# Groups of 384 edges in the message stage, one PSUM buffer each for turning and combining, and buffers lent from finished stages

## The edit

A message group is now KM = 3 chunks: 65 groups of three and one of a single chunk, 66 in all. `pturn` and `comb` have one PSUM buffer each instead of two, so TensorE's turn and combine of group g wait for ScalarE's copy of group g-1 instead of g-2; `yt` and `scale2p` share one PSUM tensor. `xdst` becomes a table with one long row per partition. Three of the four `sums` buffers, both `turned` and `st2` lie in buffers that earlier stages have done with (`zrows`, `w1f`, `usum`, `qsum`). The rings keep their numbers of buffers (4, and 6 for the gathered rows), now of three chunks. The final sweep's first loads are issued in the last 24 groups (one pair per 4) instead of the last 36 (one per 6).

```diff
+KM = 3
...
+        s.NM = -(-s.C // KM)
...
-    xdst = nc.dram_tensor("xdst", (NG, 128, K * D), f32).ap()
+    xdst = nc.dram_tensor("xdst", (128, C * D), f32).ap()
...
-                    sp.dma_start(xdst[bass.ds(g, 1)].rearrange("a p r -> (a p) r"),
+                    sp.dma_start(xdst[:, bass.ds(g * (K * D), K * D)],
                                  xs[slot][:, :, :].rearrange("p k d -> p (k d)")).then_inc(xs_stored[slot], 16)
...
-        st2 = sb("st2", [128, 4, D], f32, ph)
-        rx = [sb(f"rx{s}", [128, K, D], f32, ph) for s in range(ERING)]
-        ru = [sb(f"ru{s}", [128, K, D], f32, ph) for s in range(URING)]
-        msg = [sb(f"msg{s}", [128, K, D], f32, ph) for s in range(ERING)]
-        sums = [sb(f"msums{s}", [128, K, D], f32, ph) for s in range(ERING)]
-        turned = [sb(f"turned{s}", [128, KD, K * 128], f32, ph) for s in range(2)]
-        sel = [[sb(f"msel{s}_{k}", [128, (k + 1) * 128], f32, ph) for k in range(K)] for s in range(ERING)]
+        st2 = zrows[:, 0:4 * D].rearrange("p (j d) -> p j d", j=4)
+        rx = [sb(f"rx{s}", [128, KM, D], f32, ph) for s in range(ERING)]
+        ru = [sb(f"ru{s}", [128, KM, D], f32, ph) for s in range(URING)]
+        msg = [sb(f"msg{s}", [128, KM, D], f32, ph) for s in range(ERING)]
+        lent = (zrows[:, 0:KM * D], zrows[:, KM * D:2 * KM * D], w1f[:, :, :].rearrange("p k n -> p (k n)")[:, 0:KM * D])
+        sums = [t.rearrange("p (k d) -> p k d", k=KM) for t in lent]
+        sums += [sb(f"msums{s}", [128, KM, D], f32, ph) for s in range(len(lent), ERING)]
+        turned = [t[:, :, :].rearrange("p g d -> p (g d)")[:, 0:KD * KM * 128].rearrange("p (h j) -> p h j", h=KD)
+                  for t in (usum, qsum)]
+        sel = [[sb(f"msel{s}_{k}", [128, (k + 1) * 128], f32, ph) for k in range(KM)] for s in range(ERING)]
         scnt = sb("scnt", [128, C], f32, ph)
         tsrc = sb("tsrc", [128, C], i32, ph)
-        diag = [sb(f"mdiag{s}", [128, K, 128], f32, ph) for s in range(2)]
-        stat = sb("mstat", [128, K, 6], f32, ph)
-        mv = sb("mmv", [128, K, 2], f32, ph)
-        mrs = sb("mrs", [128, 4, K], f32, ph)
+        diag = [sb(f"mdiag{s}", [128, KM, 128], f32, ph) for s in range(2)]
+        stat = sb("mstat", [128, KM, 6], f32, ph)
+        mv = sb("mmv", [128, KM, 2], f32, ph)
+        mrs = sb("mrs", [128, 4, KM], f32, ph)
         keyrow = [ps(f"mkeyrow{s}", 512, ph) for s in range(2)]
-        pturn = [ps(f"pturn{s}", KD * K * 128, ph) for s in range(2)]
-        comb = [ps(f"mcomb{s}", K * D, ph) for s in range(2)]
-        scale2p = ps("scale2p", D, ph)
-        yt = ps("yt", K * D, ph)
+        pturn = ps("pturn", 1024, ph)
+        comb = ps("mcomb", 1024, ph)
+        ytall = ps("yt", 1024, ph)
+        scale2p = ytall[:, KM * D:(KM + 1) * D]
+        NM = sh.NM
+
+        def cols_of(g):
+
+            return min(KM, C - g * KM)
+
+        def gathered_upto(g):
+
+            return (g // URING) * (16 * KM) + 16 * cols_of(g)
+
+        def added_upto(g):
+
+            return min(g * KM, C) * 16
...
-                    sp.dma_start(rx[g % ERING][:, :, :].rearrange("p k d -> p (k d)"),
-                                 xdst[bass.ds(g, 1)].rearrange("a p r -> (a p) r")).then_inc(mx_loaded[g % ERING], 16)
-
-                first = NG - 6 * EBUF
-                for g in range(NG):
+                    sp.dma_start(rx[g % ERING][:, 0:cols_of(g), :].rearrange("p k d -> p (k d)"),
+                                 xdst[:, g * KM * D:(g * KM + cols_of(g)) * D]).then_inc(mx_loaded[g % ERING], 16)
+
+                first = NM - 4 * EBUF
+                for g in range(NM):
                     load(g)
-                    if g >= first and (g - first) % 6 == 0:
-                        load_u(sp, (g - first) // 6, (g - first) // 6)
-                        load_x(sp, (g - first) // 6, (g - first) // 6)
+                    if g >= first and (g - first) % 4 == 0:
+                        load_u(sp, (g - first) // 4, (g - first) // 4)
+                        load_x(sp, (g - first) // 4, (g - first) // 4)
 
...
             @block.gpsimd
             def _(pool):
                 def gather(g):
                     after(pool, m_a, g - URING + 1)
                     pool.sem_inc(pool_passed, 1)
-                    for k in range(K):
-                        c = g * K + k
+                    for k in range(cols_of(g)):
+                        c = g * KM + k
                         pool.indirect_dma_start(ru[g % URING][:, k, :], None, ubuf,
                                                 IOA(ap=gdst[:, c:c + 1], axis=0)).then_inc(mu_gathered[g % URING], 16)
 
                 def add(g):
                     pool.wait_ge(m_sums, g + 1)
                     pool.wait_ge(m_target, g + 1)
-                    after(pool, m_added, g * (16 * K))
+                    after(pool, m_added, added_upto(g))
                     pool.sem_inc(pool_passed, 1)
-                    for k in range(K):
-                        c = g * K + k
+                    for k in range(cols_of(g)):
+                        c = g * KM + k
                         pool.indirect_dma_start(agg2, IOA(ap=tsrc[:, c:c + 1], axis=0), sums[g % ERING][:, k, :], None,
                                                 compute_op=ALU.add).then_inc(m_added, 16)
 
                 for g in range(URING):
                     gather(g)
-                for g in range(NG):
+                for g in range(NM):
                     add(g)
-                    if g + URING < NG:
+                    if g + URING < NM:
                         gather(g + URING)
-                pool.wait_ge(m_added, NG * 16 * K)
+                pool.wait_ge(m_added, added_upto(NM))
 
...
-                    dve.wait_ge(mu_gathered[us], (g // URING + 1) * (16 * K))
-                    nc.vector.tensor_tensor(yv, ru[us][:, :, :], sc, ALU.mult).then_inc(m_a, 1)
+                    dve.wait_ge(mu_gathered[us], gathered_upto(g))
+                    nc.vector.tensor_tensor(yv, ru[us][:, 0:n, :], sc, ALU.mult).then_inc(m_a, 1)
                     between()
                     between()
+                    if n < KM:
+                        between()
...
                 def turn(g):
                     act.wait_ge(m_pt, g + 1)
                     after(act, m_comb, g - 1)
-                    nc.scalar.copy(turned[g % 2][:, :, :],
-                                   pturn[g % 2][:, :].rearrange("p (h j) -> p h j", h=KD)).then_inc(m_turned, 1)
+                    n = cols_of(g) * 128
+                    nc.scalar.copy(turned[g % 2][:, :, 0:n],
+                                   pturn[:, 0:KD * KM * 128].rearrange("p (h j) -> p h j", h=KD)[:, :, 0:n]).then_inc(m_turned, 1)
 
                 def evacuate(g):
                     act.wait_ge(m_comb, g + 1)
-                    after(act, m_added, (g - ERING + 1) * (16 * K))
-                    nc.scalar.copy(sums[g % ERING][:, :, :], comb[g % 2][:, :].rearrange("p (k d) -> p k d", k=K)).then_inc(m_sums, 1)
+                    if g >= ERING:
+                        act.wait_ge(m_added, added_upto(g - ERING + 1))
+                    nc.scalar.copy(sums[g % ERING][:, 0:cols_of(g), :],
+                                   comb[:, 0:cols_of(g) * D].rearrange("p (k d) -> p k d", k=cols_of(g))).then_inc(m_sums, 1)
 
...
-                    after(pe, m_turned, g - 1)
+                    after(pe, m_turned, g)
                     for h in range(KD):
-                        for k in range(K):
-                            for j in range(k, K):
-                                o = h * K * 128 + k * 128
-                                last = nc.tensor.matmul(pturn[g % 2][:, o:o + 128], msg[slot][:, j, h * 128:(h + 1) * 128],
-                                                        sel[slot][j][:, k * 128:(k + 1) * 128], start=(j == k), stop=(j == K - 1))
+                        for k in range(cols_of(g)):
+                            for j in range(k, cols_of(g)):
+                                o = h * KM * 128 + k * 128
+                                last = nc.tensor.matmul(pturn[:, o:o + 128], msg[slot][:, j, h * 128:(h + 1) * 128],
+                                                        sel[slot][j][:, k * 128:(k + 1) * 128], start=(j == k), stop=(j == cols_of(g) - 1))
                     last.then_inc(m_pt, 1)
 
                 def combine(g):
 
                     pe.wait_ge(m_turned, g + 1)
-                    after(pe, m_sums, g - 1)
-                    for k in range(K):
+                    after(pe, m_sums, g)
+                    for k in range(cols_of(g)):
                         for h in range(KD):
-                            last = nc.tensor.matmul(comb[g % 2][:, k * D:(k + 1) * D], turned[g % 2][:, h, k * 128:(k + 1) * 128],
+                            last = nc.tensor.matmul(comb[:, k * D:(k + 1) * D], turned[g % 2][:, h, k * 128:(k + 1) * 128],
```

(69 more changed lines are left out.)

## The computation

```python
agg = segment_sum(x[src], dst, N)
t   = relu(batchnorm(((1 + eps) * x + agg) @ W1 + b1))
u   = t @ W2 + b2 + x
y   = layernorm(x + relu(batchnorm(u)))
support = einsum('nd,od->no', y, L1_W)
out = layernorm(y + segment_sum(edge_weight[:, None] * support[dst], src, N))
```

## The kernel as it stood

| | before |
|---|---|
| median of 3 runs | 5343.04 us (5337.77 to 5345.56) |
| profiled execution, its own time | 5348.15 us |
| its span | 5346.5 us |
| busy in the span | PE 4145.4, VectorE 3804.1, ScalarE 3079.1, GpSimd 2516.9 us |
| first gather of the message stage | 3558.5 us |
| last gather of it, last add issued | 4232.8 us, 4268.9 us |
| busy in the message stage, 4000 to 4100 us | PE 63.45, DVE 57.50, ACT 40.83, POOL 72.31 us |

### Profiler output for the unedited kernel

How to read it: one execution, slowest core, us unless ns; L and a number is a source line. 1 busy time by engine, 2 the same in 40 slices (tenths; PEclk the granted TensorE clock), 3 DMA queues, 4 the chain that set the end, 5 groups by cost and what they waited for, 6 DMA issues and landing times. The chain is left out here.

```text
span 5346.5 us, 85559 instructions
## 1 busy us (share of the span) xinstructions
PE 4145.4 (78%) x27432; PEld 3085.5 (58%) x27432; DVE 3804.1 (71%) x6200; ACT 3079.1 (58%) x5451; POOL 2516.9 (47%) x1580
## 2 busy tenths in 40 slices
PE   7864448887999999999999999976666555555554
PEld 5653334444677777777777777755555455455553
DVE  2221119997778777778777777766655489999998
ACT  1211014443666666666666666644443389999999
POOL 3378860000566666666666666657777600000000
PEclk9977669998999999999999999988888877777775
DMA  9965669996555555555555555536666589999997
GB/s 396 419 150 78 97 110 407 410 410 270 217 206 209 211 211 212 210 206 208 212 212 212 207 207 208 208 110 118 118 132 158 111 332 397 393 397 394 394 398 266
DMA packets 342649, 1312.76 MB, mean 246 GB/s; under 512 B 46066, under 2 KB 98034, under 8 KB 267194
## 3 DMA queue, kind: packets, MB, share of 16 engines
q1 hardware_dynamic: 198358, 873.99, 43.1%
q0 software_dynamic: 98752, 230.92, 19.0%
q10 hardware_dynamic: 45428, 206.53, 9.5%
HBM read 821.77 MB, written 489.49 MB: 245 GB/s over the span
## 5 line engine op out<-in xcount | busy, mean ns | idle before, releaser
L803 DVE TENSOR_TENSOR tl<-tf,th 128x512 f16<-128x512 f32 (+1 forms) x784 | 1054.8, 1401 | 266.1 <-ACT th L758 266.1
L848 POOL TENSOR_TENSOR usum<-usum,ub 128x1024 f32<-128x1024 f32 x196 | 644.1, 3286 | 667.5 <-DVE ub L816 667.4
L729 PE MATMUL pc<-w2h,th 128*128 128x256 f16 x3136 | 854.8, 273 | 1.4 <-DVE ub L816 1.4
L730 PE MATMUL pc<-w2l,th 128*128 128x256 f16 x3136 | 854.8, 273 | 0.0
L731 PE MATMUL pc<-w2h,tl 128*128 128x256 f16 x3136 | 854.8, 273 | 0.0
L1274 PE MATMUL wr<-ident,wt 128*128 128x128 f32 x1568 | 317.6, 369 | 437.3 <-ACT wt L1298 437.3
L770 ACT ACTIVATE sq<-ub 128x1024 f32<-128x1024 f32 x196 | 207.2, 1057 | 778.1 <-DVE ub L816 778.1
L755 ACT ACTIVATE tf<-pt,bias,scale 128x512 f32<-128x512 f32 (+1 forms) x784 | 612.7, 781 | 9.2 <-PE pt L719 9.1
L758 ACT ACTIVATE th<-pt,bias,scale 128x512 f16<-128x512 f32 (+1 forms) x784 | 616.6, 786 | 0.0
L851 POOL TENSOR_TENSOR qsum<-qsum,sq 128x1024 f32<-128x1024 f32 x196 | 548.9, 2801 | 0.0
L419 PE MATMUL comb<-rows_x,sel 128*128 128x256 f32 x1568 | 377.4, 405 | 208.9 <-DMA rows_x<-in_x,gsrc 208.9
(11 more groups left out here) (183 smaller groups left out, 9542.3 us busy)
## 6 DMA issues: line engine op xcount, KB each, us to landing
agg<-zrows SPq DMA_DIRECT2D x198, 1024.0 KB, 10.8
xb<-in_x SPq DMA_DIRECT2D x195, 512.0 KB, 9.5
ab<-agg SPq DMA_DIRECT2D x195, 512.0 KB, 8.8
xc<-in_x SPq DMA_DIRECT2D x195, 512.0 KB, 4.9
ac<-agg SPq DMA_DIRECT2D x195, 512.0 KB, 5.9
ubuf<-ub ACTq DMA_DIRECT2D x195, 512.0 KB, 5.1
un<-ubuf SPq DMA_DIRECT2D x97, 1024.0 KB, 9.3
xn<-in_x SPq DMA_DIRECT2D x97, 1024.0 KB, 7.4
```

The costliest lines, as they stand in the source:

```text
L729: nc.tensor.matmul(o, th[s][:, k, c], w2h[:, k, :], start=(k == 0), stop=False)
L730: nc.tensor.matmul(o, th[s][:, k, c], w2l[:, k, :], start=False, stop=False)
L803: nc.vector.tensor_tensor(tl[s][:, m, 0:n], tf[:, m, 0:n], th[s][:, m, 0:n], ALU.subtract).then_inc(tl_ready, 1)
L848: nc.gpsimd.tensor_tensor(usum[0:P], usum[0:P], ub[s][0:P], ALU.add).then_inc(usum_done, 1)
```

## On the chip

Change in run time: -0.74%.

The kernel after the change takes 5302.9 us, median of 4 runs (5302.11 to 5304.83), against 5343.82 us before (4 runs, 5337.77 to 5345.56). The ratio is 0.9926, 95% interval 0.9909 to 0.9943: 0.74% faster, some 41 us. The profiled executions have spans of 5300.6 us and 5346.5 us, 45.9 us apart.

A forecast was written before the change was run, and what follows sets the result against it. GpSimd's issue of gathers and adds was taken to bound the message stage. First-add pauses (9 to 21 us) plus some 10 us of long landing waits gave 19 to 31, taken as 24: 5319 us, range 5298 to 5341 us.

The forecast's parts named there:

- Faster, by GpSimd's issue: Message stage: GpSimd, issuing gathers and adds back to back, bounds it and its gain reaches the end; faster by over 0.2%: 0.77.
- a cost paid once per group: GpSimd, first add of each group: the extra 0.29 us is a fixed cost of a group; gain then 9 us.
- Ordinary pause: GpSimd, before a group's first add: 0.59 instead of 0.30 us; if mostly landing, 28 us become 7, a gain of 21.
- This hedge: First add's extra pause: 21 us gained if mostly landing, 9 if a fixed group cost; total range 19 to 31, taken 24.
- Long pauses: GpSimd's longer landing waits in the message stage, 27.3 us in 7 cases: some 10 us expected back.
- The cost of a chunk: GpSimd per chunk: add about 1.6 us, gather about 1.0, 0.30 before each; some 3.2 us, left alone by the change.
- Start and drain: Message stage's ends: near neutral; 18 gathers instead of 12 come first, pipeline fills more slowly, last groups wait for landings as before.
- TensorE's turning products: TensorE, message stage: six block pairs per half for three chunks; 201.2 us grow to about 271, still fitting with less room.
- The feared path: TensorE, low clock and single buffers, exceeds GpSimd's 9.7 us per group: 0.8 us more each costs 53, 5372 us; slower: 0.08.

## Review

### Why the prediction was right, and where its sum was short

**Faster, by GpSimd's issue: right.** The step was that GpSimd issues gathers and adds back to back and bounds the message stage. After the change VectorE still waits 223.0 us for gathered rows, and TensorE still has 149.6 us of idle time before its turning products. The sums that GpSimd adds were ready at least 3.9 us before each group's first add before the change, and at least 4.5 us after it (the very first group aside), so no engine behind the gathers held GpSimd up. From its first gather to its last add GpSimd took 668.9 us instead of 711.9 us, 43.0 us less, and the kernel's median fell by 41 us.

**The main cause: the landing of a group's adds is now hidden by a third gather.** Before it issues the adds of a group, GpSimd waits until those of the group before have landed; its two other waits, for the sums and for the target rows, were met microseconds earlier. From the end of the last add to the first add of the next group, 3.1 us pass with no gather between. Two gathers with their pauses fill 2.6 us and leave a pause of 0.57 us; three fill 3.85 us, and only the usual 0.30 us is left. Over the stage this pause's excess fell from 23.0 to 0.1 us. That it is this and not a cost paid once per group was shown with groups of three kept and gathers moved in between a group's adds: with two gathers left between the groups' adds the kernel took 5324.44 us, and with one it took 5466.83 us (one run), against 5302.9 us with three. With groups of two and all the rest of the change kept, it took 5344.09 us against 5343.1 us before it, so table layout, single PSUM buffers and lent buffers together have no share beyond some 5 us.

On why such a wait is there, the Trainium skill, page "DMA: Bandwidth & Descriptors", section "Rules for kernel authors", says that an accumulating DMA reads its destination and writes it later with nothing held in between, so that the earlier DMA's semaphore has to be waited for. No run here tests that; every kernel kept the wait. The same page, section "Anatomy of one DMA — SWDGE (gpsimd) path", puts most of the fixed time of a DMA in the confirmation of its last write and not in its setup. The trace agrees in this much: an add holds GpSimd for 1.6 us, and in the drain another 3.1 us pass before an add that waits for its landing can start. How these 3.1 us divide between moving the rows and confirming the last write, no run here shows.

**The size: short, and held by the range.** I predicted 24 us and a time of 5319 us; the median fell by 41 us. Term by term:
- Ordinary pause: forecast 21 us if it is mostly landing and 9 us if it is a fixed cost, and the total of 24 leant between them. It is all landing: 22.9 us. This hedge is the step that was mis-sized. That 21 came so close has luck in it: it took 98 pauses with 0.29 us too much each down to 66 with 0.1, 28 us to 7; there were 84 with 0.27, 23.0 us, and after the change 0.1 us in all. The rows already spoke for the landing: the 3.19 us from one group's last add to the next one's first nearly equalled the 3.11 us of the drain.
- Long pauses: forecast 10 us, without a working, measured 11.8 us. All but 0.2 us of the gain are in the six that follow the final sweep's first loads: they were landings held up by these loads. With the loads issued behind the last load of x rows the six vanished, pauses of 7.83 and 10.45 us came behind the loads instead, and the kernel took 5304.16 us (one run). The six fell from 4.4 to 2.4 us on average. The third gather covers 1.25 us of that; why the rest came back is open.
- The cost of a chunk, 3.2 us of add, gather and their pauses, was to be left alone by the change: this step failed. GpSimd's instructions took 503.0 us instead of 509.6, 6.6 us less. The first of a row of equal instructions is the dearest (adds 1.62, 1.59, 1.56 us, gathers 1.02, 0.98, 0.95 us), and groups of three have fewer first ones. With one gather moved in between the adds of a group the sum rose to 506.5 us.
- Start and drain: forecast near neutral; the start gave 2.0 us, the drain nothing. The 2.0 us did not come again with the sweep's loads issued late, whose stage starts alike: there the first pause is 20.7 us, against 20.8 us before and 18.8 us after the change.
- TensorE's turning products: forecast 271 us, measured 260.1 us, off the path as forecast. The block pairs grow by a third (1176 to 1564 records), which makes 268 us of the 201.2 and not 271. The feared path, in which a low granted clock makes TensorE need more than GpSimd's group, did not come about; the profile's mean granted clock is 0.88 before and after.

The four gains add up to 43.3 us, and the stretch is 43.0 us shorter; the difference is rounding. The profiled executions differ by 45.9 us, because the one of after reached the message stage 5.7 us sooner, a lead that it had before any changed instruction ran, and spent 2.7 us more from there to the end.

### What to carry to other kernels

Where one engine issues two kinds of transfers and one kind must wait for its own predecessor to land, measure the landing where nothing stands between (here 3.1 us, in the drain) and put at least that much other issue work there; two gathers, which filled 2.6 us, were 0.5 us too few, and that cost 23 us over the stage. Once the wait is hidden, a larger group has nothing more to win from it; no larger group was run here. Strict alternation of the two kinds made the landing 0.7 us later (3.9 against 3.2 us); with one gather between the adds and two behind them it did not. A pause that the trace puts down to "issue" may still be a wait for a transfer, if it is longer than its neighbours. And where the trace names a releaser, look when that one was done: here it named VectorE for a pause of 1.76 us, whose work had been ready for 30 us.

### What the runs showed that was not expected

- An indirect DMA of 128 rows costs GpSimd by its place in the row: adds 1.62, 1.59, 1.56 and 1.55 us, gathers 1.02, 0.98 and 0.95 us; strictly alternating, 1.60 and 0.99 us. The reason was not looked for.
- With one gather between the groups' adds and the two others among the adds, the next group's add started 3.9 us (median) after the last add instead of 3.1 to 3.2 us. After three adds in a row and one gather it was 3.08 us, in one case, which points to the alternation. Why is open.
- Two loads of 1 MB on SyncE's queue held up the landing of GpSimd's adds: pauses of 3.7 to 5.6 us with two gathers in between, 1.8 to 3.0 us with three. Issuing all twelve loads of the six pairs together moved the loss and didn't lessen it, in the one run of it.
